# Attention stage: q separated by head and the output's high part made on GpSimd, reciprocals turned by VectorE's 32x32 transpose, v projected ahead of the output

## The diff under test

- q: ACT copies the projection of q once, whole, into a new buffer `qp`; POOL makes from it the two halves separated by head (one zero where the other has the head), two instructions per item, two steps behind. The first scores of a unit wait for a semaphore `q_done`.
- The output's high part `oTh` is made by POOL, right ahead of the low part, no longer by ACT.
- Reciprocals: PE's transpose through the scores' bank and DVE's copy of it are gone. DVE makes the reciprocals into columns of a 128 x 32 buffer (16 columns for even, 16 for odd groups) and transposes it in blocks of 32 x 32 straight to `rrow`. SyncE writes the rows in four DMAs per group instead of two.
- v is projected ahead of the output projection, in steps 8 to 11, and the output in steps 12 to 15. The shifts of v are issued after two of the unit's four spreads instead of after three; the store and the load of the residual are issued by other rules and a unit later or at a unit's start.
- On PE the product with v comes behind the projections and the next scores in its step, no longer ahead. Pairs of semaphores become single ones, and the multiply, the high and the low part are one or more steps further behind or moved (LAG_M 7 to 8; high part 8 to 9, low part 9).

```diff
-    LAG_I, LAG_RS, LAG_T, LAG_C, LAG_SC, LAG_V, LAG_M, LAG_H = 1, 2, 3, 4, 3, 5, 7, 8
-    LAG_YS, LAG_YA, LAG_L = 5, 6, 9
+    LAG_I, LAG_Q, LAG_RS, LAG_T, LAG_C, LAG_V, LAG_M, LAG_H = 1, 2, 2, 3, 4, 5, 8, 9
+    LAG_YS, LAG_YA, LAST = 5, 6, 10
     ITEMS = [("x", 0), ("x", 1), ("q", 0), ("k", 0), ("q", 1), ("k", 1)] + \
-        [("o", t) for t in range(UT)] + [("v", t) for t in range(UT)]
+        [("v", t) for t in range(UT)] + [("o", t) for t in range(UT)]
...
+        qp = sb("a_qp", [P, KD, UL], fp32)
...
-        rsum = sb("a_rsum", [P, PR, BLK], fp32)
-        rrow = [sb(f"a_rrow{i}", [GRP * BLK, P], fp32) for i in range(2)]
+        rsum = sb("a_rsum", [P, 2 * GRP * BLK], fp32)
+        rrow = [sb(f"a_rrow{i}", [P, 2 * GRP * BLK], fp32) for i in range(2)]
...
     # SyncE
-                rr = rr_dram[r].rearrange("(c s) (j t) -> s c j t", s=2, j=BLK)
-                for s in range(2):
-                    sp.dma_start(rr[s], rrow[r][:, s * WIN:(s + 1) * WIN]).then_inc(rr_in[r], 16)
-                sp.wait_ge(rr_in[r], 32 * (n // 2 + 1))
+                to = rr_dram[r].rearrange("(c s) (j h t) -> c j s h t", s=2, j=BLK, t=32)
+                for q in range(4):
+                    rows = slice(32 * q + GRP * BLK * r, 32 * q + GRP * BLK * (r + 1))
+                    sp.dma_start(to[:, :, q // 2, q % 2, :], rrow[r][rows, :]).then_inc(rr_in[r], 16)
+                sp.wait_ge(rr_in[r], 64 * (n // 2 + 1))
...
                 if not last:
                     if not first:
-                        sp.wait_ge(s_done, w * STEPS)
+                        sp.wait_ge(s_done, w * STEPS + GRP)
                     sp.dma_start(kT[1 - u][:, :, 0:WIN], kT[u][:, :, UL:UL + WIN]).then_inc(halo_in, 16)
+                if w > 1:
+                    store(w - 2)
...
                 if not first:
                     spread(4 * w - 1)
+                if w > 1:
+                    sp.wait_ge(res_out[u], 16 * (w // 2))
+                    sp.dma_start(res[u][:, :, :], xv[:, w * UT:(w + 1) * UT, :]).then_inc(res_in[u], 16)
                 spread(4 * w)
                 spread(4 * w + 1)
-                if not first:
-                    store(w - 1)
-                spread(4 * w + 2)
-                if not first and not last:
-                    sp.wait_ge(res_out[1 - u], 16 * ((w + 1) // 2))
-                    sp.dma_start(res[1 - u][:, :, :], xv[:, (w + 1) * UT:(w + 2) * UT, :]).then_inc(res_in[1 - u], 16)
                 if not last:
-                    freed(w, (NI - 2, NI - 1))
+                    freed(w, (O_FIRST - 2, O_FIRST - 1))
                     if first:
                         sp.wait_ge(pads, 1)
                     shifts(1 - u)
+                spread(4 * w + 2)
+            store(UNITS - 2)
             spread(GROUPS - 1)
             store(UNITS - 1)
...
     # POOL
-                n = group_at(t, LAG_L)
+                for w, i, kind, j in ended(t, LAG_Q):
+                    if kind == "q":
+                        pool.wait_ge(item_free[i % 2], count[w, i] + 1)
+                        for s in range(2):
+                            ins = pool.tensor_scalar(qz[(w + 1) % 2][:, j, :, s, :],
+                                                     qp[:, j, :].rearrange("p (n t) -> p n t", n=UB),
+                                                     parity[:, s:s + 1], 0.0, ALU.mult, ALU.add)
+                        ins.then_inc(q_done, 1)
+                n = group_at(t, LAG_H)
                 if n is not None:
+                    pool.wait_ge(o_full, n + 1)
+                    pool.tensor_copy(o_cols(oTh, n), of[:, n % 2, :]).then_inc(o_high, 1)
                     pool.wait_ge(o_high, n + 1)
                     pool.tensor_tensor(o_cols(oTl, n), of[:, n % 2, :], o_cols(oTh, n).bitcast(fp32), ALU.subtract)\
                         .then_inc(o_low, 1)
...
     # ACT
-                    for s in range(2):
-                        ins = act.activation(qz[u][:, j, :, s, :], psA[bank][:, :].rearrange("p (n t) -> p n t", n=UB),
-                                             ACT.Copy, scale=parity[:, s:s + 1])
-                    ins.then_inc(item_free[bank], 1)
+                    if w > 0:
+                        act.wait_ge(q_done, KD * (w - 1) + j + 1)
+                    act.activation(qp[:, j, :], psA[bank][:, :], ACT.Copy).then_inc(item_free[bank], 1)
...
-            for t in range(ALL + LAG_H + 1):
-                n = group_at(t, LAG_H)
-                if n is not None:
-                    act.wait_ge(o_full, n + 1)
-                    act.activation(o_cols(oTh, n), of[:, n % 2, :], ACT.Copy).then_inc(o_high, 1)
+            for t in range(ALL + LAST):
...
     # DVE (the multiply at LAG_M now stands ahead of these two in its step)
-                    dve.reciprocal(rsum[:, slots, :], sums[:, slots, :]).then_inc(rsum_done, 1)
-                n = group_at(t, LAG_SC)
-                if n is not None:
-                    dve.wait_ge(row_done, n + 1)
-                    if n >= 2:
-                        dve.wait_ge(rr_in[n % 2], 32 * (n // 2))
-                    dve.tensor_copy(rrow[n % 2][:, :], psR[0:GRP * BLK, 0:P]).then_inc(row_out, 1)
+                    dve.reciprocal(rsum[:, half * GRP * BLK:(half + 1) * GRP * BLK].rearrange("p (c j) -> p c j", j=BLK),
+                                   sums[:, half * GRP:(half + 1) * GRP, :]).then_inc(rsum_done, 1)
+                    dve.wait_ge(rsum_done, n + 2)
+                    if n >= 2:
+                        dve.wait_ge(rr_in[half], 64 * (n // 2))
+                    dve.transpose(rrow[half][:, :], rsum[:, :]).then_inc(row_out, 1)
...
     # PE
-                n = group_at(t, LAG_SC)
-                if n is not None:
-
-                    pe.wait_ge(rsum_done, n + 1)
-                    pe.wait_ge(max_done, min(t, ALL) * BLK)
-                    pe.transpose(psR[0:GRP * BLK, 0:P],
-                                 rsum[:, n % 2 * GRP:(n % 2 + 1) * GRP, :].rearrange("p c j -> p (c j)"), m.eye[:, :])\
-                        .then_inc(row_done, 1)
...
-                if t % 2 == 0 and t + 2 < ALL:
-                    n = group_at(t, LAG_SC)
-                    if n is not None:
-                        pe.wait_ge(row_out, n + 1)
-                    scores(t + 2)
```

More of the change, by code:

```diff
@@ L892, in attention_phase @@
         bank_of = (0, 1, 0, 2)
-        psR = psS[1]
         psP = [ps("a_psP0"), ps("a_psP1")]
@@ L903, in attention_phase @@
         max_done, exp_done, rsum_done = (sem(f"a_{n}") for n in ("max", "exp", "rsum"))
-        row_done, row_out = sem("a_row"), sem("a_row_out")
+        row_out = sem("a_row_out")
         rr_in, rall_in = two("a_rr_in"), two("a_rall_in")
-        t_done, pT_done = two("a_t_done"), two("a_pT_done")
+        t_done, pT_done = sem("a_t_done"), sem("a_pT_done")
+        q_done = sem("a_q_done")
         pv_done = sem("a_pv_done")
@@ L1105, in read_item @@
                     add_out(w, i, j)
-            for t in range(ALL + LAG_M + 1):
+            dve.memset(rsum[:, :], 1.0).then_inc(rsum_done, 1)
+            for t in range(ALL + LAST):
                 if t < ALL:
@@ L1146, in _ @@
                         .then_inc(o_full, 1)
+                n = group_at(t, LAG_RS)
+                if n is not None:
+                    half = n % 2
+                    if n == 0:
+                        dve.wait_ge(rsum_done, 1)
+                    dve.wait_ge(exp_done, (n + 1) * GRP * BLK)
+                    dve.reciprocal(rsum[:, half * GRP * BLK:(half + 1) * GRP * BLK].rearrange("p (c j) -> p c j", j=BLK),
[4 more added lines that the diff above has]
+                    dve.transpose(rrow[half][:, :], rsum[:, :]).then_inc(row_out, 1)
+                g = lagged(t, LAG_C)
+                if g is not None:
+                    dve.wait_ge(t_done, g + 1)
+                    if g >= PTR:
+                        dve.wait_ge(pv_done, (g - PTR) // GRP + 1)
+                    dve.tensor_copy(pT[:, g % PTR, :, :].rearrange("p c q -> p (c q)"), psP[g % 2][:, :])\
+                        .then_inc(pT_done, 1)
+                for w, i, kind, j in ended(t):
+                    read_item(w, i, kind, j)
             for i in range(O_FIRST, O_FIRST + UT):
@@ L1192, in scores @@
                 if s == 0:
-                    for i in (O_FIRST - 2, O_FIRST - 1):
-                        pe.wait_ge(item_free[i % 2], i // 2 + 1 if w == 0 else count[w - 1, i] + 1)
+                    if w > 0:
+                        pe.wait_ge(q_done, KD * w)
+                    for k in ((V_FIRST - 2, V_FIRST - 1) if w == 0 else (V_FIRST - 1,)):
+                        pe.wait_ge(item_free[k % 2], k // 2 + 1 if w == 0 else count[w - 1, k] + 1)
                     if w > 0:
@@ L1211, in _ @@
             scores(0)
-            for t in range(ALL + LAG_V + 1):
-                n = group_at(t, LAG_SC)
-                if n is not None:
-                    pe.wait_ge(rsum_done, n + 1)
```

(21 more changed lines are left out.)

24 lines of the change are left out of this document (6 added, 18 removed).

## The program it belongs to

```python
qkv = (x @ w_qkv).reshape(B, L, 3, N_HEADS, D_HEAD)
...
scores = jnp.einsum('bhnqd,bhnkd->bhnqk', qb, k_kv) * scale
scores = jnp.where(_band_mask(nb), scores, NEG_INF)
attn = jax.nn.softmax(scores, axis=-1)
ob = jnp.einsum('bhnqk,bhnkd->bhnqd', attn, v_kv)
out = ob.reshape(B, N_HEADS, L, D_HEAD).transpose(0, 2, 1, 3).reshape(B, L, D)
return out @ w_out
...
x = x + _L0_attn_ref(xn, ...) + _L0_ffn_ref(xn, ...)
```

## The kernel as it stood

| what | value |
|---|---|
| median of 3 runs | 751.29 us (750.82 to 752.04) |
| the profiled execution's own time, and its span | 753.59 us, 751.8 us |
| granted TensorE clock, mean | 0.958 |
| PE busy | 695.6 us (93%) |
| PE weight loads (PEld) | 605.8 us (81%) |
| ACT (ScalarE) busy | 469.3 us (62%) |
| DVE (VectorE) busy | 449.2 us (60%) |
| POOL (GpSimd) busy | 348.2 us (46%) |
| exp on ACT (L1082), 512 instructions | 198.3 us, 396 ns each |
| transposes of the probabilities on PE (L1227), 512 | 81.8 us, 284 ns each |
| high part on ACT (L1074), 28 between 440 and 720 us | 11.6 us, 414 ns each |
| q separation on ACT (L1063), 16 and 12 in that stretch | 10.1 and 7.5 us, 683 and 682 ns each |
| turn of the reciprocals on PE (L1218), 30 in it | 8.3 us, 276 ns each |
| copy of the turned rows on DVE (L1129), 30 in it | 8.3 us, 277 ns each |

### Its profile

One profiled execution on the slowest core, in us unless ns is written; L12 is line 12 of the kernel. 1 busy time (PEld: TensorE's weight loads), 2 busy tenths in 40 slices (PEclk: granted clock), 3 DMA queues, 4 the chain that ended last, 5 costly groups with the idle time before them and its releaser, 6 DMA issues. The chain is left out here.

```text
span 751.8 us, 20032 instructions
## 1 busy us (share of the span) xinstructions
PE 695.6 (93%) x6872; PEld 605.8 (81%) x6873; DVE 449.2 (60%) x1678; ACT 469.3 (62%) x1503; POOL 348.2 (46%) x482
## 2 busy tenths in 40 slices
PE   6563999999999999999999998999999999999784
PEld 3352799898998989989899896888898888888673
DVE  7982442534425344253442514888888988888872
ACT  4652652916529165291652905998989889898960
POOL 4646451524525245252452306366655656555740
PEclk8986899999999999999999997999999999999977
DMA  9735042222422224222241014142534526252411
GB/s 307 263 104 166 11 127 80 78 94 70 130 80 79 88 70 133 83 77 84 70 133 36 0 44 144 39 119 81 153 114 113 145 76 181 74 132 73 126 64 36
DMA packets 57946, 76.60 MB, mean 102 GB/s; under 512 B 8208, under 2 KB 50448, under 8 KB 57872
## 3 DMA queue, kind: packets, MB, share of 16 engines
q1 hardware_dynamic: 51376, 58.83, 25.3%
q0 software_dynamic: 6144, 16.79, 7.6%
q10 hardware_dynamic: 352, 0.04, 0.0%
HBM read 51.95 MB, written 17.04 MB: 92 GB/s over the span
## 5 line engine op out<-in xcount | busy, mean ns | idle before, releaser
L1082 ACT ACTIVATE a_p<-a_p,a_nmax 128x128 f32<-128x128 f32 x512 | 198.3, 396 | 31.0 <-DVE a_nmax L1115 30.2
L750 DVE TENSOR_TENSOR m_hl<-m_hf,m_hh 128x512 fp32r<-128x512 f32 x128 | 93.3, 729 | 99.6 <-ACT m_hh L707 99.6
L66 PE MATMUL m_psY<-m_w2h,m_hh 128*128 128x256 f32 x512 | 145.0, 283 | 0.0
L66 PE MATMUL m_psY<-m_w2l,m_hh 128*128 128x256 f32 x512 | 143.9, 281 | 0.0
L66 PE MATMUL m_psY<-m_w2h,m_hl 128*128 128x256 f32 x512 | 143.8, 281 | 0.0
L703 ACT ACTIVATE m_hf<-m_psF,b1T 128x512 f32<-128x512 f32 x128 | 88.2, 689 | 65.9 <-PE m_psF L66 50.8
L1115 DVE CUSTOM_DVE_ANT_0 a_p<-a_psS,mask 128x128 f32<-128x128 f32 x512 | 116.4, 278 | 20.9 <-PE a_psS L1205 15.1
L671 POOL CAST m_w2h<-raw 128x256 fp32r<-128x256 f32 x64 | 25.9, 405 | 177.6 <-PE m_psY L66 120.6
L66 PE MATMUL m_psF<-m_xh,w1h 128*128 128x512 f32 x256 | 103.5, 404 | 1.9 <-DVE m_xl L727 1.9
L66 PE MATMUL m_psF<-m_xl,w1h 128*128 128x512 f32 x256 | 101.8, 398 | 0.0
L66 PE MATMUL m_psF<-m_xh,w1l 128*128 128x512 f32 x256 | 101.8, 398 | 0.0
(11 more groups left out here) (192 smaller groups left out, 1403.2 us busy)
## 6 DMA issues: line engine op xcount, KB each, us to landing
raw<-in_L_ffn_w SPq DMA_DIRECT2D x16, 1024.0 KB, 5.5
y_scratch<-y SPq DMA_DIRECT2D x64, 128.0 KB, 1.7
n_xin<-in_L_attn_x SPq DMA_DIRECT2D x8, 512.0 KB, 7.8
xn_scratch<-n_xn SPq DMA_DIRECT2D x8, 512.0 KB, 7.6
a_res<-in_L_attn_x SPq DMA_DIRECT2D x8, 512.0 KB, 4.7
a_rall<-recip_scratch SPq DMA_DIRECT2D x32, 128.0 KB
out<-a_res SPq DMA_DIRECT2D x8, 512.0 KB, 3.3
xnr<-xn_scratch SPq DMA_DIRECT2D x7, 512.0 KB, 6.3
```

What stands on the lines that cost most here:

```text
L66: last = pe.matmul(out, a, b, start=(n_start and i == 0), stop=(n_stop and i == n - 1))
L750: dve.tensor_tensor(hl[:, u // HC, u % HC, :], hf[:, u % FR, :], hh[:, u // HC, u % HC, :].bitcast(fp32), ALU.subtract).then_inc(hl_done, 1)
L1082: act.activation(e, e, ACT.Exp, scale=-1.0, bias=nmax[:, r, j:j + 1], accum_out=sums[:, r, j:j + 1]).then_inc(exp_done, 1)
```

## Forecast, written ahead of the run

The prediction took TensorE to bound the stretch that changes. Its terms summed as 751.3 - 3 - 2 - 3 + 1 = 744.3, and it forecast 744.5 us, range 738 to 751.

## Measured

The kernel now needs 1.5% less time.

The kernel after takes 740.63 us (median of 4 runs, 738.91 to 741.44), beside 751.66 us for the kernel before on the same chip. The ratio is 0.9848, with a 95% interval of 0.9823 to 0.9872: by the ratio it is 11.4 us faster, 9.6 to 13.3 us by the interval. The profiled execution's span went from 751.8 to 739.6 us.

The account below looks back on a forecast made before the run.

Parts of the forecast that it names:

- TensorE bounds the full units, and work taken from ACT gives nothing: From 540 to 580 us TensorE is busy throughout at full clock, so work taken from ACT gives nothing by itself.
- The turn costs 0.10 us of TensorE in each group, about 3 us, and the waits around it 2 us more: Taking the transpose of the reciprocals off TensorE in 32 groups saves about 3 us, and its waits 2 us more.
- The first term: The transpose of the reciprocals leaves TensorE in each of 32 groups, 0.10 us each, about 3 us in all.
- The second term: TensorE's wait for DVE's row copy and the change of work around it, estimated at 2 us over the whole span.
- The last unit's stall, 3 us: At the last unit's hand-over, the 5.64 us row write, the multiply's wait and the lower clock: a gain of 3 us.
- the earlier shifts: v ahead of the output puts the shifts of v earlier, part of the 3 us at the last unit's hand-over.
- relaxed deadline: The output projected behind v relaxes the deadline of the output's low part; no size was given.
- The multiply one step later: DVE's multiply comes one step later while its rows leave a step earlier, counted within the last unit's 3 us.
- 1 us more at the tail: At the kernel's end, four row writes per group instead of two and the DVE transpose cost 1 us.
- POOL's high part: POOL makes the output's high part more slowly than ACT, named against the gain without its own size.
- The strongest way to slower: SyncE late with the spread by 0.5 us in seven units, POOL's lateness as much again, gains absent: about 758 us.

## Looking back

### Why the prediction was right, and which terms were off

The prediction said 744.5 us with a range of 738 to 751, and 0.80 for faster. The measured time is 740.63 us, 11.4 us below the kernel before on the same chip (ratio 0.9848, 0.9823 to 0.9872). Direction and range held; the forecast gain of 7 us was too small.

The main cause is the end of a stall in the last of the eight units. In the kernel before, a small write of reciprocals waited there behind large DMAs, and TensorE stood and then ran at half of its clock (0.51 from 713 to 720 us). Two parts of the change end it together, and each was measured alone in the kernel before. With v projected first and the DMAs issued in the new order alone the kernel takes 747.76 us, ratio 0.9938, about 4.6 us less, and the last unit is 5.7 us shorter. With the turn of the reciprocals alone moved from TensorE to DVE it takes 744.81 us, ratio 0.9907, about 7.0 us less: by the trace 2.6 us in the last unit, 3.4 in the tail behind its last scores, and only 1.3 in the six full units. The whole change gives 7.9 us in the last unit, 4.3 in the full units and 1.4 in the tail. The two ratios multiply to 0.9845 beside 0.9848 for the whole change, but that the sum agrees is in part luck: together the two parts alone give 3.6 us too little in the full units and 3.8 us too much in the tail.

- **TensorE bounds the full units, and work taken from ACT gives nothing.** Right. With the high part and the q separation put back on ACT the kernel takes 740.32 us, the same. The relief of ACT shows in the trace as 0.3 us per full unit, 1.9 us over the six, but 0.6 us of it goes in the tail, 0.5 in the first unit, and the medians show none of it.
- **The turn costs 0.10 us of TensorE in each group, about 3 us, and the waits around it 2 us more.** Right in size: the six full units are 4.3 us shorter and the first one 0.4 us. The first term holds: with the turn alone moved to DVE the full unit of the kernel before goes from 34.38 to 33.96 us at its lowest, the four turns of 0.107 us, and to 34.17 us in the mean. The second term came out in size but mostly from something else. The prediction named TensorE's wait for the row copy, and in the kernel before that wait is 0.6 us in all, with none in the six full units. What gave the rest is the work around it, which the prediction had only in those words: without the later place of the product with v in its step the full unit of the kernel after is 34.00 instead of 33.66 us, 2 us over the six, and 33.98 us with ACT's work back on ACT. That the 2 us fit is therefore in part luck. The later place did not pay where the turn was on TensorE. With the turn put back on TensorE in the kernel after, DVE waits 1.66 us for it in the stretch read, in its in-order program, is late with the read of a projection's bank, and TensorE stands 0.75 us before it can transpose x; that run has full units of 34.64 us and takes 746.59 us, 6 us more than the kernel after.
- **The last unit's stall, 3 us.** The mechanism was right and the size wrong: this is the term that was mis-sized most. From its first to its last scores the last unit went from 30.61 to 22.75 us, 7.9 us. The prediction named the write of 5.64 us, the multiply's wait and the lower clock, and put 3 us on them without working it out. The two pairs of steps at the stall took 8.01 and 5.77 us in the kernel before and take 3.22 and 3.27 us in the kernel after, 7.3 us less. 5.7 us of the 7.9 come with v first and SyncE's order alone (24.89 us), 2.6 us with the turn on DVE alone (28.04 us), since the rows then land earlier and the clock is low for a shorter time.
- **Why v first helps.** The prediction named the earlier shifts; that was right and incomplete: the output projection also moves from steps 8 to 11 to steps 12 to 15. With the shifts alone put late again the kernel takes 743.65 us, 3 us more, with 2.2 us of it in the last unit. With the output again ahead of v, the shifts late, the lags one step shorter and everything else as in the kernel after, it takes 752.12 us, as slow as the kernel before: the residual load, now issued at a unit's start, takes 4.64 us to land, POOL stands for it, and the output's low part comes too late for a projection in steps 8 to 11. The prediction gave this "relaxed deadline" no price; by these waits it is what keeps the gain. Nor does it help to move the residual load alone: in the kernel before that shortens the row write from 5.64 to 2.96 us and leaves the time at 750.25 us (ratio 0.9988, 0.9968 to 1.0008).
- **The multiply one step later.** The prediction counted it on the side of the gain. It is none: with the multiply and the high part one step earlier again the kernel takes 738.23 us.
- **1 us more at the tail.** Wrong in sign. The tail is 1.4 us shorter, 25.47 instead of 26.85 us, and 3.35 us shorter with the turn on DVE alone. Four row writes do take 2.5 us of issue instead of 1.26, but before, the last turn stood behind 3 us of TensorE's work, at a granted clock of 0.66 (730 to 735 us); from the last scores' start to the issue of the last rows it was 9.4 us, and it is 7.6 us now. The late product with v and the later multiply cost part of that again: with the product back at its old place the tail is 23.65 us, with the shorter lags 24.48. POOL's high part is not slower either: 397 ns against ACT's 414.
- **The strongest way to slower, SyncE late with the spread (the reading back of the reciprocals that the multiply needs).** It did not come. One pair of steps is 0.2 to 0.8 us longer in some full units than in others (33.44 us at the lowest, 33.66 in the mean), 1.3 us in all, but it is not the spread. In the longest one the time lies inside the 64 products with v, which take 1.78 us instead of 1.03, and no wait stands in front of them. The chain there, and the same work one group later (start us, us):

```profile
620.12 1.07 PE a_psO L1256 x46
...
621.25 0.65 PE a_psO L1256 x17
...
629.41 1.03 PE a_psO L1256 x64
```

  Why these products are slow in some units no run shows.

### What to carry to other kernels

A short operation on the full engine, whose result another in-order engine waits for, can cost more than its own duration: the wait makes that engine late, and its lateness comes back to the full engine through the buffers it should have freed. Whether it does depends on the order around it. Here 0.43 us of turns per unit cost 0.98 us when they were put back into the kernel after, but no more than their duration in the full units of the kernel before. Moving them to DVE, which was itself nine tenths busy, still gave some 7 us alone in the kernel before, most of it where the engines stand and wait for one another: in the last unit and in the tail.

When the parts of a change are measured alone, compare them stage by stage too. Here the two totals multiplied to the whole within 0.0003 although their shares of the full units and of the tail were each off by almost 4 us.

A small DMA on the path should not be issued behind large ones that have time, and a large one that is moved out of its way lands late for somebody: ask who waits for it in order, and what stands behind him. Here the later residual load brought nothing by itself (750.25 us); it paid together with the projection order that gave it slack.

At the end of a kernel look for work that waits for more than it needs: doing half of the last projection ahead of the last group took the kernel from 740.63 to 736.29 us.

### What the runs showed of the hardware

- A DVE transpose of 128 x 32 float32 in blocks of 32 x 32 takes 0.21 us, less than the 0.28 us of the copy of 16 x 128 out of PSUM that it replaces. Since it turns only inside its blocks, a row of 128 comes out in four pieces on four sets of partitions, hence the four DMAs. The Trainium skill, "VectorE: DVE Perf Modes", section "The three transpose paths", says the same of the blocks; it gives 311 ns for 128 x 128 in bf16 and no figure for this shape.
- The time that SyncE takes to issue a DMA does not grow with its bytes: 0.59 us in the median for the 2 KB of a row write, 0.46 for the 512 KB of a residual load. But where several large DMAs had been issued just before, four of them took 3.16 to 4.22 us instead of 2.51, so the issue itself is held up too. First from the kernel before with the turn alone on DVE, then from the kernel after with the output ahead of v (start us, us):

```profile
689.45 2.53 SPq L951 DMA_DIRECT2D recip_scratch<-a_rrow  x4
...
697.51 1.77 SPq L961 DMA_DIRECT2D a_vs<-a_va  x1
699.38 3.16 SPq L951 DMA_DIRECT2D recip_scratch<-a_rrow  x4
```

```profile
702.38 4.22 SPq L952 DMA_DIRECT2D recip_scratch<-a_rrow  x4
```

- A write of 4 KB took 5.64 us with 512 KB of residual and 768 KB of shifts ahead of it on the same engine's queue, 2.96 us with the shifts alone. The Trainium skill, "DMA: Bandwidth & Descriptors", section "Queues, rings and completion order", says that on each DMA engine an issuing engine's descriptors are consumed in ring order; the two durations agree.
- POOL copies 128 x 256 float32 to fp32r in 397 ns where ACT takes 414, while its subtraction of the same shape takes 733 ns.
